# A 512-token stream for the output and down projections, and a second layer norm with the model dimension on partitions

## The diff under test

Output and down projections hold 128x128 tiles of `wo` and `w2` as weights and stream 512 tokens. The residual (loaded again, transposed by the host), the sums and the result then have the model dimension on partitions. The second norm's mean and variance come from products with a matrix of 1/256; the deviation goes through DRAM to be spread over the partitions; no transposes are left after the first norm. The diff, cut to its core:

```diff
-    return [("X", c + 1, k) for k in range(KD)] if p == PAIRS - 3 else []
+    return [("X", 1, k) for k in range(KD)] if u == PAIRS - 3 else []
+
+
+def statistic(u):
+
+    return {10: [("M", 2, 0)], 12: [("S", 2, 0)]}.get(u, [])
...
-        o_hi = sb("o_hi", [P, BH, 2, SEQ], F32R)
-        o_lo = sb("o_lo", [P, BH, 2, SEQ], F32R)
+        o_hi = sb("o_hi", [P, 2, 2, BH, SEQ], F32R)
+        o_lo = sb("o_lo", [P, 2, 2, BH, SEQ], F32R)
+        ln_f = sb("ln_f", [P, 2, TOK])
+        ln_row = sb("ln_row", [P, TOK])
+        ones = sb("ones", [P, P], F32R)
+        rstd_dram = nc.dram_tensor("rstd_dram", (HALVES, P, TT), F32, kind="Internal").ap()
         cos_sb = sb("cos_sb", [P, SEQ])
...
+            def spread_deviation(i):
+                sp.wait_ge(rstd_done, i + 2)
+                sp.dma_start(rstd_dram[i - 2], rstd[:]).then_inc(rstd_stored, 16)
+                sp.wait_ge(rstd_stored, 16 * (i - 1))
+                row = rstd_dram[i - 2].rearrange("p t -> (p t)").unsqueeze(0).broadcast_to([P, TOK])
+                sp.dma_start(ln_row[:], row).then_inc(row_loaded, 16)
...
+            sp.wait_ge(xn_dve, TT)
+            load_residual(0)
+            sp.wait_ge(xn_act, TT)
+            load_residual(1)
+            load_chunk(13)
+            load_chunk(14)
+            spread_deviation(2)
+            load_chunk(15)
+            spread_deviation(3)
+            for n in (0, 1, 2, 3):
                 sp.wait_ge(out_done, n + 1)
-                sp.dma_start(out[n], x_sb[:, n, :]).then_inc(stored, 16)
-            sp.wait_ge(stored, 16 * HALVES * TT)
+                store(sp, n)
...
-            def project_out(u, b):
+            def project_out(u, k):
 
                 c, p = divmod(u, PAIRS)
-                pe.wait_ge(o_lo_done, 2 * u + b + 1)
+                pe.wait_ge(o_lo_done, 2 * u + 2)
                 wait_low_weights(pe, CHUNK_NO[("wo", p // 2)])
                 if c and p == 0:
-                    pe.wait_ge(x2_done, BH * (c - 1) + b + 1)
+                    pe.wait_ge(x2_done, KD * (c - 1) + k + 1)
                 for h in range(2):
-                    w = slice(AT_O + (2 * p + h) * D, AT_O + (2 * p + h + 1) * D)
-                    for t in range(2):
-                        a = slice(t * P, (t + 1) * P)
-                        last = product(y_bank[b][:, t * D:(t + 1) * D], o_hi[:, b, h, a], o_lo[:, b, h, a],
-                                       w_hi[:, w], w_lo[:, w], p == 0 and h == 0 and t == 0,
-                                       p == PAIRS - 1 and h == 1 and t == 1, shared=True)
+                    at = AT_O + (2 * p + h) * D + k * P
+                    w = slice(at, at + P)
+                    last = product(y_bank[k][:], w_hi[:, w], w_lo[:, w], o_hi[:, u % 2, h, :, :], o_lo[:, u % 2, h, :, :],
+                                   p == 0 and h == 0, p == PAIRS - 1 and h == 1)
                 if p == PAIRS - 1:
                     last.then_inc(y_full, 1)
 
+            def sum_over_d(o, i, j, full):
+
+                pe.wait_ge(ones_set, 1)
+                pe.wait_ge(sum_lo_done, 2 * (i - 2) + j + 1)
+                pe.matmul(o, ones[:], ln_hi[i], start=True, stop=False)
+                pe.matmul(o, ones[:], ln_lo[i], start=False, stop=True).then_inc(full, 1)
...
-            def down(c, h, tiles):
+            def down(c, h, k):
 
                 pe.wait_ge(hid_lo_done, c * HT + h + 1)
-                for t in tiles:
-                    if h == 0 and c:
-                        pe.wait_ge(out_done, t + 1)
-                    elif h == 0 and t == 0:
-                        pe.wait_ge(x2_done, HALVES * BH)
-                        pe.wait_ge(t_free, W2_TILES)
-                    elif h == 0 and t == 2:
-                        pe.wait_ge(t_free, W2_TILES + KD)
-                    a = slice(t * P, (t + 1) * P)
-                    last = product(down_bank[t][:, 0:D], hid_hi[:, h, a], hid_lo[:, h, a],
-                                   w2_tile(w_hi, h), w2_tile(w_lo, h), h == 0, h == HT - 1)
-                    if h == HT - 1:
-                        last.then_inc(down_full, 1)
+                if h == 0 and c == 0:
+                    pe.wait_ge(t_free, W2_TILES)
+                last = product(down_bank[c][k][:], w2_tile(w_hi, h, k), w2_tile(w_lo, h, k),
+                               hid_hi[:, h, :], hid_lo[:, h, :], h == 0, h == HT - 1)
+                if h == HT - 1:
+                    last.then_inc(down_full, 1)
...
             for u in range(FIRST_UNIT, UNITS + 1):
                 if u < UNITS:
                     scores(u, S_FIRST0)
                     scores(u, S_SECOND)
-                if u == 0:
-                    fill(START[10:])
                 if u == UNITS:
                     up(0, 2)
-                if u > 1:
-                    project_out(u - 2, 1)
-                if u:
-                    attend(u - 1, 1)
+                project_out(u - 2, 1)
+                attend(u - 1, 1)
                 if u < UNITS:
                     fill(values(u)[:1])
                     scores(u, S_FIRST1)
                     fill(values(u)[1:2] + queries(u))
-                if u:
-                    project_out(u - 1, 0)
+                if u == UNITS:
+                    up(0, 3)
+                project_out(u - 1, 0)
                 if u in (UNITS - 2, UNITS - 1):
                     up(0, u - UNITS + 2)
                 if u < UNITS:
                     fill(values(u)[2:3])
                     attend(u, 0)
-                    fill(values(u)[3:] + key(u) + turned(u))
-            up(0, 3)
+                    fill(values(u)[3:] + key(u) + turned(u) + statistic(u))
             project_out(UNITS - 1, 1)
-            for h in range(4, HT):
-                up(0, h)
-                if h in (4, 6):
-                    transform(h - 4)
-                    transform(h - 3)
+            up(0, 4)
+            transform(0)
+            transform(1)
+            sum_over_d(y_bank[0][:], 3, 0, stat_full)
+            up(0, 5)
+            up(0, 6)
+            sum_over_d(y_bank[1][:], 3, 1, stat_full)
+            transform(2)
+            transform(3)
+            up(0, 7)
             for k in range(KD):
-                pe.wait_ge(t_free, W2_TILES - KD + k + 1)
-                transpose_norm(t_bank[k], t_full, 3, k)
-            for tiles in ((0, 1), (2, 3)):
                 for h in range(HT):
-                    down(0, h, tiles)
+                    down(0, h, k)
             for h in range(HT + 3):
                 if h < HT:
                     up(1, h)
                 if h >= 3:
-                    down(1, h - 3, range(TT))
+                    for k in range(KD):
+                        down(1, h - 3, k)
...
+            def high_sum(i, j):
+                act.wait_ge(sum_done, 2 * (i - 2) + j + 1)
+                act.activation(ln_hi[i], ln_f[:, 0, :], ACT.Copy).then_inc(sum_hi_done, 1)
+
+            def square(i, k):
+                if i == 2 and k == 1:
+                    act.wait_ge(lin_free, LIN_NO[("M", 2, 0)] + 1)
+                else:
+                    act.wait_ge(centred_done, 2 if i == 3 and k == 0 else 1 if i == 2 else 3)
+                act.activation(ln_f[:, k, :], centred[i][:, k, :], ACT.Square).then_inc(square_done, 1)
+
+            def high_ffn(i, k):
+                act.wait_ge(scaled, KD * (i - 2) + k + 1)
+                if i == 2:
+                    act.wait_ge(lin_full, LIN_NO[("Q", 1, HEADS - 1)] + 1)
+                else:
+                    act.wait_ge(up_full, HT)
+                act.activation(xt_hi[:, k, :], centred[i][:, k, :], ACT.Copy).then_inc(xf_hi_done, 1)
...
             high_hid(3)
+            high_sum(3, 0)
             high_w2(1)
-            for n in range(4, HALVES * HT):
+            silu(4)
+            high_hid(4)
+            high_t(0)
+            high_t(1)
+            square(3, 0)
+            square(3, 1)
+            silu(5)
+            high_hid(5)
+            high_sum(3, 1)
+            silu(6)
+            high_hid(6)
+            high_t(2)
+            high_t(3)
+            silu(7)
+            high_hid(7)
+            high_ffn(3, 0)
+            high_ffn(3, 1)
+            for n in range(HT, HALVES * HT):
                 silu(n)
-                if n == 6:
-                    high_t(2)
-                    high_t(3)
                 high_hid(n)
-                if n == 4:
-                    high_t(0)
-                    high_t(1)
-                if n == 7:
-                    high_t(4)
-                    high_t(5)
-            for n in (5, 7):
...
+            def add_attention(c, k):
+                dve.wait_ge(y_full, KD * c + k + 1)
+                dve.wait_ge(xr_loaded[c], 16)
+                dve.tensor_tensor(xr[:, c, k, :], y_bank[k][:], xr[:, c, k, :], ALU.add).then_inc(x2_done, 1)
+
+            def add_rows(i, j):
+                if j:
+                    dve.wait_ge(square_done, KD * (i - 1))
```

(119 more changed lines are left out.)

129 lines of the change are left out of this document (65 added, 64 removed).

## What the kernel has to compute

```python
def _layernorm(x, eps=1e-05):
    m, v = jnp.mean(x, -1, keepdims=True), jnp.var(x, -1, keepdims=True)
    return (x - m) / jnp.sqrt(v + eps)

# attention: 16 query heads, 4 key/value heads of 128, rotary embedding, causal
# linear attention with a decay exp(-lam * (i - j)) per head, then wo
x = x + attention(_layernorm(x), wq, wk, wv, wo)

def _L0_ffn_ref(x, W1, W2, W3):                     # hidden width 1024
    hidden = jax.nn.silu(x @ W1.T) * (x @ W3.T)
    hidden = fwht(hidden)                           # Walsh-Hadamard transform over 1024
    return hidden @ W2.T
x = x + _L0_ffn_ref(_layernorm(x), W1, W2, W3)
```

## Where the time went without the edit

| | before |
|---|---|
| median of the runs, us | 268.0 |
| profiled execution: span, us | 265.9 |
| TensorE (PE) matmul busy | 260.6 us, 98% |
| VectorE (DVE) busy | 204.3 us, 77% |
| ScalarE (ACT) busy | 167.7 us, 63% |
| GpSimd (POOL) busy | 141.6 us, 53% |
| share of PE in the chain that ended last | 87% |
| mean granted TensorE clock | 1.000 |

### One profiled run, no edit

The page is one execution under the profiler, slowest core; times in us unless marked ns, Lnnn a source line. Parts: engine busy times, 40 slices in busy tenths (PEclk is TensorE's granted clock), DMA queues, the critical chain, the costliest instruction groups (busy, mean ns, idle before and its releaser), DMA issues.

```text
span 265.9 us, 4254 instructions
## 1 busy us (share of the span) xinstructions
PE 260.6 (98%) x1506; PEld 228.1 (86%) x1506; DVE 204.3 (77%) x339; ACT 167.7 (63%) x282; POOL 141.6 (53%) x102
## 2 busy tenths in 40 slices
PE   7998999999999999999999999999999999999995
PEld 6877788888989889788988889898898879988895
DVE  4999999999979898679899787995477984153333
ACT  3896997977897666655876868974362551043230
POOL 3067874878889366335687897899329100000000
PEclk9999999999999999999999999999999999999999
DMA  6952242032220000000020020200000001100002
GB/s 214 333 222 81 80 159 81 17 140 81 79 79 2 2 1 0 2 0 2 0 79 0 2 79 2 81 0 2 0 0 2 0 0 42 40 0 2 0 0 79
DMA packets 5779, 13.23 MB, mean 50 GB/s; under 512 B 640, under 2 KB 2816, under 8 KB 5760
## 3 DMA queue, kind: packets, MB, share of 16 engines
q1 hardware_dynamic: 5040, 12.26, 13.2%
q10 hardware_dynamic: 720, 0.72, 0.8%
HBM read 11.93 MB, written 1.05 MB: 49 GB/s over the span
## 4 chain that ended last, share of the span: by engine, by line
PE 87%; DVE 9%; issue 2%; ACT 1%; POOL 0%; DVEq 0%; POOLq 0%
PE bank L333 29%; PE bank L334 28%; PE bank L335 27%; PE bank L363 2%; PE bank L349 1%; DVE v_hid L1042 1%; DVE w_lo L1023 1%; DVE rope_b L1117 1%; DVE rope_a L1053 1%; DVE stats L978 1%; DVE rope_b L1061 1%; DVE x_sb L1141 1%; DVE xn L1009 1%; DVE xt_lo L1036 0%; DVE w_lo L1137 0%
## 5 line engine op out<-in xcount | busy, mean ns | idle before, releaser
L879 POOL TENSOR_TENSOR qk<-rope_a,rope_b 128x512 f32<-128x512 f32 x34 | 47.2, 1390 | 32.4 <-DVE rope_b L1061 32.2
L333 PE MATMUL bank<-xt_hi,w_hi 128*128 128x512 f32 x140 | 55.2, 395 | 1.0 <-DVE v_hid L1042 0.9
L334 PE MATMUL bank<-xt_lo,w_hi 128*128 128x512 f32 x140 | 54.7, 391 | 0.0
L335 PE MATMUL bank<-xt_hi,w_lo 128*128 128x512 f32 x140 | 54.5, 389 | 0.0
L886 POOL TENSOR_TENSOR q_hid<-qk,q_hid 128x512 fp32r<-128x512 f32 x29 | 39.2, 1362 | 9.5 <-ACT q_hid L691 9.4
L698 ACT ACTIVATE p_hi<-bank 128x512 fp32r<-128x512 f32 x48 | 28.7, 598 | 14.3 <-DVE bank L1093 13.3
L333 PE MATMUL bank<-w_hi,o_hi 128*128 128x256 f32 x128 | 36.2, 283 | 0.0
L334 PE MATMUL bank<-w_lo,o_hi 128*128 128x256 f32 x128 | 36.2, 283 | 0.0
L335 PE MATMUL bank<-w_hi,o_lo 128*128 128x256 f32 x128 | 36.2, 283 | 0.0
L1061 DVE TENSOR_TENSOR rope_b<-rope_b,sin_sb 128x512 f32<-128x512 f32 x40 | 36.0, 900 | 0.0
L1053 DVE TENSOR_TENSOR rope_a<-bank,cos_sb 128x512 f32<-128x512 f32 x40 | 27.4, 685 | 9.9 <-ACT rope_b L683 9.3
(11 more groups left out here) (90 smaller groups left out, 615.6 us busy)
## 6 DMA issues: line engine op xcount, KB each, us to landing
w_raw<-in_w SPq DMA_DIRECT2D x6, 512.0 KB, 3.2
decay_sb<-in_decay SPq DMA_DIRECT2D x4, 512.0 KB, 4.3
w_raw<-in_wo SPq DMA_DIRECT2D x4, 512.0 KB, 3.7
w_raw<-in_wq SPq DMA_DIRECT2D x3, 512.0 KB, 3.3
out<-x_sb SPq DMA_DIRECT2D x6, 128.0 KB, 1.8
w_raw<-in_wv SPq DMA_DIRECT2D x1, 512.0 KB, 5.6
x_sb<-in_x SPq DMA_DIRECT2D x2, 256.0 KB, 6.1
w_raw<-in_wk SPq DMA_DIRECT2D x1, 384.0 KB, 6.0
```

The lines of the kernel that those rows point to most:

```text
L333: pe.matmul(o, a_hi, b_hi, start=first, stop=False, skip_group_check=shared)
L334: pe.matmul(o, a_hi, b_lo, start=False, stop=False, skip_group_check=shared)
L335: return pe.matmul(o, a_lo, b_hi, start=False, stop=last, skip_group_check=shared)
L879: pool.tensor_tensor(qk[:, r % 2, :], rope_a[:, r % 2, :], rope_b[:, r % 2, :], ALU.add).then_inc(rope_sum_pool, 1)
```

## On the chip

Run time went up by 10.2%.

The kernel after the change takes 294.8 us (median of 4 runs, 294.15 to 296.79) against 268.0 us before. The ratio is 1.1018, with a 95% interval of 1.0978 to 1.1058. The forecast was 270.4 us, in a range of 266.8 to 272.8 us. The profiled execution took 296.8 us with a span of 295.0 us, against 265.9 us before. It was the longest of the four, 2.0 us above the median, so the trace has some 2 us more to account for than the medians differ by.

A forecast was written before the change was run, and what follows sets the result against it. TensorE, busy 98% of the span, was taken as the bound, plus new waits in its list. Terms of -5.0 + 2.5 + 5.4 gave +2.9 us, taken somewhat lower for overlap: 270.4 us, range 266.8 to 272.8 us.

The forecast's parts named there:

- The transposes: Second norm on TensorE: sixteen transposes go, 1.0 us per eight, -2.0 us.
- the products with ones: Second norm on TensorE: eight products with the ones matrix are added, +1.8 us.
- the longer tail: End of the kernel: one 512-wide addition and a store of double size, some +0.7 us.
- The wait of 0.5 us: TensorE, ahead of one eight of the transposes: a wait of 0.5 us goes with them.
- the wait for both sequences: Two units without query projections: output projection streams both sequences, waits for the low part, about 0.85 us each, +1.7 us.
- 1.3, 2 and 0.4 us: Second half's norm: first sum's low part late on VectorE; second sum's VectorE work exceeding TensorE's; variance pick before last transforms.
- The trip through DRAM: Second half's norm: the trip is hidden behind 11 us of down products.
- in sum -5.0 + 2.5 + 5.4: Whole kernel: work saved, work added and new waits give +2.9 us; somewhat less taken, since waits partly overlap.

## Review

### Why the prediction was wrong

**What bounds the kernel.** The forecast took TensorE as the bound and added any wait in its list to the time. That held: TensorE's own work shrank, and the 29.1 us that the span grew are its gaps, its half clock and the tail.

**What the streams save.** 2.5 us were forecast for 288 products of 512 columns in place of 576 of 256. The two traces give 3.2 us, at 0.230 and 0.227 us per product against 0.120. The transposes (2.0 us) against the products with ones (1.8 us) and the longer tail (0.6 us) came as forecast. The wait of 0.5 us that was to go with eight of the transposes was 0.3 us: 0.5 us is the whole distance between two starts, of which a product takes 0.23 us.

**The waits of the second half's norm and of unit 15.** In unit 15 the wait for both sequences left a gap of 0.9 us, where 0.85 us were forecast. In unit 14, with the same forecast, the gap was 1.5 us even with the norm and the split out of SBUF taken away. For the second half's norm 1.3, 2 and 0.4 us were forecast, 3.7 us together; the gaps were 2.5, 0.9 and 0.8 us, 4.2 us together, of which the last stands at 0.6 us even in the kernel with the norm left out. None of the three sizes was right, so that the sums lie close is luck, and 1.4 us of half clock came behind the first. The trip through DRAM was indeed hidden there: VectorE waited 3.25 us for the row while TensorE went on with the down products.

**The failed step: "in sum -5.0 + 2.5 + 5.4".** These are the work that goes, the work that comes and the new waits. The list of new waits ended with units 14 and 15 and the second half's norm. The first half's second norm runs through units 9 to 14 in the lists of all engines, and the forecast gave it no price; for unit 14 it had 0.85 us, for the wait for both sequences. This is the main cause: TensorE stood in units 10 to 14 for 14.5 us, of which 4.1 us stayed with the norm left out and 1.5 us with the input split out of PSUM besides. With the whole norm left out, in both halves, the kernel took 275.5 us instead of 294.8 us. Two mechanisms make up the larger part.

The first is a wait in an in-order list. ScalarE's rounding of each sum was listed right behind GpSimd's addition, which stood behind a weight subtraction of 2.4 us. ScalarE stood 5.2 and 5.3 us, and with it the rounding of the next unit's scores. With that rounding and GpSimd's subtraction behind it moved a few operations down, and no work taken away, the kernel took 288.3 us: 6.5 us of the loss, the half clock behind one of the gaps included.

The second is where the operands lie. VectorE used to split the up projections' input out of PSUM, in 1.27 us for two operations, beside a GpSimd that was just as busy. Now VectorE scales and splits it with two operands in SBUF, next to a busy GpSimd: 4.12 and 2.35 us for two each, 0.69 us for one where GpSimd has nothing to do. They stand ahead of the low part that TensorE needs in unit 14, and TensorE stood 6.2 us. In the kernel with the norm kept this price was read from the rows and not tested by itself. In a kernel without the norm the same two subtractions took 3.64 us from SBUF and 1.27 us from PSUM, and the kernel 275.5 and 271.7 us; GpSimd's rows beside them hold the same operations. So the source of the operand is what counted, and not the place in the list. The Trainium skill, SBUF — State Buffer, "Who interferes with whom", says that an instruction of VectorE with two SBUF inputs contends with one of GpSimd that reads SBUF. The traces agree, with 3.64 against 1.27 us on VectorE and 3.38 against 2.54 us for GpSimd's two subtractions there. The trip through DRAM, which the chain of waits names with 6.3 us just ahead of this place, is not the cause: with a constant row in its place the time fell by only 1.5 us, since VectorE reached the scaling only 0.4 us before the row landed.

**A term that was not in the sum: the clock.** The gaps at 41, 146, 199 and 234 us, with 2.06 to 6.16 us of idle TensorE, are each followed within 2 us by 7 to 12 products at half rate (0.43 us for 512 columns), which is 1.2 GHz. They cost 6.9 us. A gap thus cost more than its own length: the one in unit 14 took 6.3 us and 2.4 us behind it. The Trainium skill, TensorE: Matmul & The Clock Gate, "What's actually happening", calls half rate the default state, which activity releases. The traces agree: the first products of each trace stand 0.43 us apart, and the granted clock was 0.57 between 199 and 206 us, after a stretch without a product; in the kernel whose gaps behind the first 10 us all stayed under 1 us it did not fall again. But one gap, 2.52 us at 172 us, was followed by no half clock.

**The early order.** The forecast said nothing of units 0 to 3, though the diff moves the output projections there and asks for query projection 8 right behind a block of scores where 2.6 us of other products used to lie between, while VectorE was busy 98% of the time from 10 to 40 us. Gaps of 4.3 us and a stretch of half clock came; 1.1 us of the gaps stand in the profiled execution alone. Bringing the order back gave 2.2 us, of which 1.5 us were gained by unit 10; the rest goes with a half clock behind a later gap that happened not to come.

**What remains open.** With norm, SBUF split and early order undone, the wide streams still took 269.1 us against 267.8 us, where the saving of the streams and of the transposes alone would have given less than before. Small gaps in the first units, 3.2 us, nearly all waits for VectorE, gaps of 2.0 us in and behind units 14 and 15, and the longer tail eat it. That a faster TensorE meets VectorE's limit in the first units fits the rows; it was only argued. Two gaps of 1.0 and 1.6 us in units 11 and 13, which the norm also brought, have a cause read from rows alone. No kernel with the whole norm kept and all three causes mended was run.

### What to carry to other kernels

Where one engine is busy 98% of the span and every engine has a fixed list, go through each list and give every operation that a change adds a place and a price, in all stages and not only at the end: what it waits for, and what stands behind it. Moving an intermediate from PSUM to SBUF changes what VectorE and GpSimd do to each other, even where shapes and counts stay the same. And price a gap in TensorE's list by more than its length where it is as long as those here, 2 us and more, since half clock may follow.

### What the runs showed of the hardware that was not expected

- Two 128x512 subtractions on VectorE with both operands in SBUF took 3.64 us beside a busy GpSimd and 0.69 us each with GpSimd idle; with one operand in PSUM they took 1.27 us for both, beside a busy GpSimd too.
- After TensorE had stood idle for 2.4 us, at 146 us, the next five distances between starts were still 0.23 to 0.34 us, and then the clock halved for some 3 us; after 2.5 us of idle time, at 172 us in the same trace, it did not fall at all. Over all traces of this case, 16 of the 20 gaps of 2.0 us and more behind the first 25 us were followed by half clock, and none of those of 1.4 us and less. So gaps of like size may or may not bring it, and a change's time moves with that.
- The row of 512 deviations needed 2.1 us to DRAM and 3.4 and 4.2 us back, spread over 128 partitions, while the loads of 512 KB of weights took between 3.2 and 6.1 us (medians by tensor).
